# Order of matmuls and activations inside a step of the first attention (eight cores)

## The diff under test

On TensorE, a step of the first attention issues scores, then the values' product, then all maximum units of the step (before: scores, first unit, values' product, other units). On ScalarE, a step issues the exponential and then all relus of the step (before: first relu, exponential, other relus). VectorE's order stays: add of the near bias, then the maxima, then small work. The second attention (`causal`) keeps its order.

```diff
@@ ScalarE, turn
                     for i, (u, *_) in enumerate(steps):
                         maxima = [] if causal else planned(i, b, hg)
-                        for m in maxima[:1]:
-                            odd_after(m[0], m[3])
                         if u is not None:
...
                             act.activation(prob[:, j % 2, heads[0]:heads[-1] + 1, lo:], score_view(u, heads, lo),
                                            ACT.Exp).then_inc(s_exp, 1)
-                        for m in maxima[1:]:
+                        for m in maxima:
                             odd_after(m[0], m[3])
@@ TensorE, turn
                         if u is not None:
                             scores(n, hg, u)
-                        if maxima:
+                        if causal and maxima:
                             m = maxima.pop(0)
                             max_scores(m[0], m[2], m[3])
                         for lo, hi in ranges:
```

## The computation

```python
# x: 16 sequences x 1024 x 256, 16 heads of 16
q, k, v = (split_heads(h @ W.T + bias) for W, bias in ...)
pos_bias = rel_embed[buckets]                 # by relative position, constant far away
gated_bias = gate_out * pos_bias[None]        # gate_out: one factor per head and query
scores = jnp.einsum('bhid,bhjd->bhij', q, k) * scale + gated_bias
attn = jax.nn.softmax(scores, axis=-1)
out = jnp.einsum('bhij,bhjd->bhid', attn, v)
```

## Baseline

| | before |
|---|---|
| time, median of 3 runs | 1078.25 us (1076.4 to 1079.23) |
| profiled execution: its time, span of its slowest core | 1076.05 us, 1074.3 us |
| TensorE matmul busy | 902.9 us (84%) |
| VectorE busy | 761.5 us (71%) |
| ScalarE busy | 635.8 us (59%) |
| GpSimd busy | 419.8 us (39%) |
| exponential of the first attention | 256 of 1019 ns |
| relu of the first attention | 232 of 598 ns (256 with other banks) |
| 160 to 240 us: TensorE, VectorE, ScalarE, GpSimd busy | 77.50, 63.49, 67.77, 53.23 of 80 us |

### Its profile

How to read it: one execution, slowest core, us unless ns; L and a number is a source line. 1 busy time by engine, 2 the same in 40 slices (tenths; PEclk the granted TensorE clock), 3 DMA queues, 4 the chain that set the end, 5 groups by cost and what they waited for, 6 DMA issues and landing times. The chain is left out here.

```text
span 1074.3 us, 19858 instructions; the slowest of 8 cores (1065.8 to 1074.3 us)
## 1 busy us (share of the span) xinstructions
PE 902.9 (84%) x7340; PEld 387.2 (36%) x7340; DVE 761.5 (71%) x1669; ACT 635.8 (59%) x805; POOL 419.8 (39%) x460
## 2 busy tenths in 40 slices
PE   2974789999999999999988475776899999998863
PEld 1551323333333333333322353322344444443342
DVE  4744858787877878787854796458788888885187
ACT  1345668888888888888877122320466566666511
POOL 5235437666666766665565300110011112222100
PEclk9986979999999999999999777556799999998876
DMA  6399882393836262642140510144231533302012
GB/s 158 29 227 222 120 133 48 82 132 81 135 85 87 68 92 50 101 67 52 30 105 2 181 40 29 43 78 112 39 48 20 131 50 51 51 14 57 13 51 71
DMA packets 68021, 85.58 MB, mean 80 GB/s; under 512 B 21539, under 2 KB 40819, under 8 KB 67700
## 3 DMA queue, kind: packets, MB, share of 16 engines
q1 hardware_dynamic: 64516, 80.24, 39.3%
q10 hardware_dynamic: 2912, 3.81, 1.2%
q0 software_dynamic: 496, 0.26, 0.1%
HBM read 61.48 MB, written 21.77 MB: 77 GB/s over the span
## 5 line engine op out<-in xcount | busy, mean ns | idle before, releaser
L1244 POOL TENSOR_TENSOR Anear<-Agates,tabs 128x484 f32<-128x484 f32 (+2 forms) x256 | 240.7, 941 | 167.8 <-DVE Asc L1393 164.6
L1299 ACT ACTIVATE Aprob<-Asc 128x1024 f32<-128x1024 f32 x256 | 260.8, 1019 | 19.6 <-DVE Asc L1393 18.5
L1299 ACT ACTIVATE Cprob<-Csc 128x1024 f32<-128x1024 f32 (+4 forms) x176 | 149.9, 872 | 115.0 <-PE Csc L1449 114.6
L1393 DVE TENSOR_TENSOR Asc<-Asc,Anear 128x484 f32<-128x484 f32 (+2 forms) x256 | 155.8, 608 | 83.6 <-PE Asc L1457 78.1
L1327 DVE TENSOR_REDUCE Cmx<-Cmp 128x1 f32<-128x512 f32 (+3 forms) x276 | 176.1, 662 | 37.5 <-PE Cmp L1548 23.5
L1323 DVE CUSTOM_DVE_ANT_0 Aabove<-Amp,Aabove 128x512 f32<-128x512 f32 x232 | 159.6, 688 | 33.7 <-PE Amp L1510 30.2
L1276 ACT ACTIVATE Aabove<-Amp 128x512 f32<-128x512 f32 x232 | 138.8, 598 | 75.3 <-PE Amp L1491 70.4
L1585 PE MATMUL Aop<-Aprob,values 128*17 128x256 f32 x2048 | 159.7, 385 | 11.1 <-ACT Aprob L1299 10.6
L1216 POOL TENSOR_SCALAR_AFFINE_SELECT Cprob<-Cprob 128x512 f32<-128x512 f32 x64 | 40.6, 634 | 232.5 <-ACT Cprob L1299 232.4
L1467 PE MATMUL Amp<-tabsb,item 128*128 128x242 bf16 (+2 forms) x464 | 102.6, 264 | 25.2 <-POOL item L1224 14.5
L1457 PE MATMUL Asc<-AQA,AKA 99*128 99x512 bf16 (+9 forms) x440 | 97.4, 325 | 2.3 <-ACT Aprob L1299 2.0
(11 more groups left out here) (251 smaller groups left out, 1267.1 us busy)
## 6 DMA issues: line engine op xcount, KB each, us to landing
Agates<-gate SPq DMA_DIRECT2D x16, 1024.0 KB, 7.3
AQA<-q SPq DMA_DIRECT2D x35, 128.0 KB
o<-group_out SPq DMA_DIRECT2D x64, 64.0 KB, 2.1
item<-o SPq DMA_DIRECT2D x4, 1024.0 KB, 5.3
tabs<-skew SPq DMA_DIRECT2D x32, 121.0 KB, 8.9
AKA<-k SPq DMA_DIRECT2D x30, 128.0 KB
CQA<-q SPq DMA_DIRECT2D x30, 128.0 KB
q<-parts SPq DMA_DIRECT2D x4, 768.0 KB, 11.4
```

Source lines behind the costliest of these rows:

```text
L1244: pool.tensor_tensor(near[:, u % 2, 0:hi - lo], gates[:, g, lo:hi], tabs[:, hg * G + g, place], ALU.mult).then_inc(s_prod, 1)
L1299: act.activation(prob[:, j % 2, heads[0]:heads[-1] + 1, lo:], score_view(u, heads, lo), ACT.Exp).then_inc(s_exp, 1)
L1393: vec.tensor_tensor(sc[:, u % 2, lo:hi], sc[:, u % 2, lo:hi], near[:, u % 2, 0:hi - lo], ALU.add).then_inc(s_near, 1)
```

## On the chip

New time over old: 1.0308, so slower.

The changed kernel takes 1112.99 us (median of four) against 1078.26 us: a ratio of 1.0308, 95% interval 1.0266 to 1.035. One of the four executions, of 1188.74 us, fell in a slower state, with a granted clock of 0.77 on one die; the ratio leaves it out, and without it the median is 1111.43 us. So the change costs 3.1%, 33.2 us. The prediction was 1103 us, with a range of 1086 to 1120.

A forecast was written before the change was run, and what follows sets the result against it. The prediction took a two-step loop through add, exponential, relu and difference bias to bound the first attention. Ordinary steps 15 us, two-maximum steps 5 and VectorE's small work 5 summed to 25 us, giving 1103 us, 8 times in 10 within 1086 to 1120.

The forecast's parts named there:

- TensorE sets the step, and the change removes no work.: First attention before the change: TensorE's nearly gapless work sets the 1.71 us step; the change removes no work.
- The loop over two steps: First attention: maximum, add, exponential, relu, difference bias, next even scores form a loop of 3.69 us, 1.85 a step against 1.71.
- The slack that the prediction gave the exponential behind its add: ScalarE in the first attention: the exponential starts 0.1 to 0.7 us after its add is done.
- 0.08 us in 190 ordinary steps, 15 us: First attention: mean loss of 0.08 us over about 190 ordinary steps, 15 us in all.
- almost nothing for the narrow adds: Both ends of the sequence: with narrower adds the loop is nearly no longer than the step before the change.
- Two-unit steps, 0.4 us in each of 14: Steps with two maxima: the second lacks the value product between and waits for the relu; about 0.4 us each, 5 us.
- VectorE's small work in the loop, 5 us: Casts and copies between maximum and add: some 7 in each of 7 turns at 0.1 us or so, 5 us.
- The strongest way to the other side: Relu in time, add's slack covers the swap, TensorE stays bound: about 1074 us; chances 0.07 faster by over 0.3%, 0.07 within.

## Review

### Why the prediction was right in its size and half wrong in its mechanism

The change moved three pieces of work inside a step of the first attention: on TensorE the value product went ahead of the maximum units (each a few bias products, then even scores and differences for the maximum), so that it directly follows the scores, and on ScalarE the exponential went ahead of the relu. The kernel went from 1078.3 to 1113.0 us in the median (ratio 1.0308, 1.0266 to 1.035); 1103 us was forecast, in a range of 1086 to 1120.

**The main cause.** In the ordinary step, TensorE's own sequence became 0.10 us longer, because the scores (whole array) are now followed by the value product (column tiles) and no longer by the bias products (whole array too). From their start to the next work the scores take 0.54 us instead of 0.45. The step goes from 1.72 to 1.82 us. With TensorE's half of the change alone, and the relu back in front, the steps of the first half of a turn took the same 1.82 to 1.85 us, but for the block starts (the steps whose value product is the first of a new block of keys, and so needs the newest exponential). With the value product replaced by a full-array product (recorded at 0.62 us, the other at 0.63), the first two steps of a turn, counted from VectorE's copy of the transposed maxima, took 1.65 us in the new order and 1.62 in the old, where they had taken 1.83 and 1.73. At 0.10 us in each of some 29 steps of a turn, this is 2.9 of the 5.1 us that a turn lost, some 20 of 33 us in seven turns. The Trainium skill, "TensorEngine Tiling (Array Packing)", Key Properties, says that changing the tiling mode drains TensorE; the trace agrees in so far as the one change of shape more costs about 0.1 us, and the weight load behind the scores, 0.16 us ahead of its matmul in the kernel before, now starts together with it. The drain itself is not seen, and the full-array product also changed float32 to bf16 and the width of the weights, so that for this neighbour the shape was not isolated. What speaks for the shape is the even scores, bf16 row tiles, which in the changed kernel stand between whole-array work: they take 0.33 us for 512 columns, where half of the scores' 0.45 us for 1024 columns would be an estimated 0.22, so about a tenth is paid there too, without any change of type.

**The rest, about 2.2 us a turn, some 13 us,** comes from the exponential now being behind the add and ahead of the relu. TensorE's idle time before the value product for a late exponential rose from 3.3 to 9.3 us between 195 and 540 us, and single steps behind VectorE's copies went from 1.75 to 2.36 and from 1.74 to 2.23 us. The 2.2 us are what the tenths leave. Read along TensorE over one turn of the changed kernel, the gaps beyond the usual lengths are 1.6 us before the value product and 1.0 us before the bias products, where the kernel before has 0.7 us in all, so this reading gives 1.9 us. No run takes this part away alone.

**Is the main cause enough by itself?** No; other bounds lie close behind. With a full-array product in both orders, which takes the tenth away, the new order was still 34 us behind (1095.2 against 1061.3 us): TensorE then waited 14.1 us for late exponentials and 9.0 us for late relus between 195 and 540 us (4.5 and 0 in the old order), and where the relu held it the step was about 1.77 us. With the relu halved alone, ordinary steps stayed at 1.82 us. With the full-array product and the halved relu together, 1087.3 us, the late exponential at block starts still held it (17.0 us).

Point by point:

- *"TensorE sets the step, and the change removes no work."* Right, and incomplete in the point that mattered: the same matmuls in another order take longer. This is the step that failed: the sum has no term for TensorE's own sequence, as if it kept its 1.71 us. It measured 1.80.
- *The loop over two steps (maximum, add, exponential, relu, difference bias), 3.69 us, 1.85 a step.* It exists, but is shorter: about 1.77 us a step where it was laid bare, in the new order with the full-array product. In the changed kernel it lies just under TensorE's 1.82; the relu ended at 224.81 us and the waiting bias started at 225.00. With ScalarE's half alone, where the add also starts later, it was the bound and cost 7.8 us a turn (1129.7 us). The slack that the prediction gave the exponential behind its add, 0.1 to 0.7 us, was 0.45 us in the one-unit steps from 223 us and 0.80 behind the second of two units; no term rests on it.
- *0.08 us in 190 ordinary steps, 15 us, and almost nothing for the narrow adds.* The mean was near, the cause wrong: steps with the narrow add (0.48 us) lost the same 0.10 us as those with the wide one (0.67 us). A loss that doesn't change with the add's width can't come from a loop that contains the add.
- *Two-unit steps, 0.4 us in each of 14.* A little too much: 0.24 us (first of a turn) and 0.42 us (second), each over two intervals. With TensorE's half alone, where no bias waited for a relu, 0.23 and 0.25 us were lost there already, so the late relu makes only 0.17 us of it.
- *VectorE's small work in the loop, 5 us.* Right in kind and too small: the two copies alone cost 0.61 + 0.49 us a turn, less the tenths 0.9 us, some 6 us in seven turns. What I had not seen is the path by which a late exponential strikes, the value product at the start of a key block.
- *The strongest way to the other side: the relu comes in time and TensorE stays the bound, about 1074 us.* Its condition did come true in ordinary steps, and the time still rose, for TensorE's sequence had grown.

So the total, 25 us forecast against 33, was near by luck in its largest term: two errors, a loop too long and a sequence too short, stood for each other.

Each half alone is worse than both: 1129.7 us for ScalarE's and 1150.9 us for TensorE's, 1113.0 together. The exponential first needs early scores, which TensorE's half gives (the add starts 0.62 us behind the start of the maximum, 1.09 without it); the product first needs an early exponential, which ScalarE's half gives (up to 1.09 us of standing at each block start without it).

### What to carry to other kernels

When only the order of matmuls changes, count which neighbours differ in array shape before and after, and read from the trace what each pair costs from start to start; here one more change was 0.10 us a step, 20 us in all. Then follow every loop through the other engines anew, with the wait that each instruction has at its new place. A test that takes away one bound only shows how far the next one is, so pair it with the same edit in the old order, as was done here.

### What the runs showed of the hardware beyond expectation

- Scores of 1024 columns took 0.45 us up to a whole-array bias product and 0.54 us up to column tiles; 512 columns on row tiles took 0.33 us up to either kind of neighbour.
- Four whole-array bf16 products of 256 columns took 0.46 us up to the bias, the eight float32 matmuls on column tiles 0.56 us.
- Behind scores on the whole array, the weight load of a whole-array product started 0.16 us ahead of its matmul, that of the column-tiled product together with it.
- Over the seven turns that compute maxima TensorE's busy time rose by 19.4 us (391.8 to 411.2) with the same 3416 matmuls and a granted clock of 0.98 and 0.99: the recorded length of a matmul runs past the start of the next (229.29 + 0.61 us against 229.83), so that a longer handover shows as busy time, not as a gap.
